# Mixture-of-experts, attention, mixture-of-experts: the last batch's shared expert moved behind the expert blocks, the routing spread over nine steps

### What is the reference?

```python
x = x + 0.5 * ffn(layernorm(x))
x = x + attention(layernorm(x))
x = x + 0.5 * ffn(layernorm(x))

def ffn(xf):                                   # (tokens, 256)
    scores = sigmoid(xf @ gate_w.T)            # (tokens, 8)
    topk_w, topk_idx = top_k(scores, 2)
    topk_w = 2.5 * topk_w / (topk_w.sum(-1) + 1e-20)
    shared_out = silu(xf @ shared_wg.T) * (xf @ shared_wu.T) @ shared_wd.T
    h = silu(einsum('td,efd->etf', xf, exp_wg)) * einsum('td,efd->etf', xf, exp_wu)
    all_out = einsum('etf,edf->etd', h, exp_wd)
    picked = all_out[topk_idx, token]
    return shared_out + (topk_w[..., None] * picked).sum(over the two)
```

### What does the change do?

The step loop stops after N_FRONT = 9 steps. The steps 9 to 11 (the shared expert of batch 3) run after the last block, in both phases, on all four compute engines. The result of batch 3 is added in the second phase after the third batch is mixed, in the first phase by VectorE early in attention, from PSUM; the first projection of attention takes other banks for that. The routing chain is laid out over fewer steps: both rounds of `choose` stand in step 3, `mark_slots` and `invert` come earlier. The weight pieces move on GpSimd: none in steps 3 and 4, three after each of the steps 0 to 2, and pieces 2 to 4 wait for the second batch's normalised tokens. The ring of gathered tokens has 8 places and not 12, since batch 3's normalised tokens must stay. `mixed` is loaded in halves of a batch, and the tokens are mixed in such halves.

```diff
@@ -48,11 +48,12 @@
 AT_LOGITS = {1: 1, 2: 2, 3: 3}
-N_SCORES, N_COUNT, N_PLACE, N_INVERT = 3, 5, 6, 8
-TAKES, PUTS = 12, 8
+N_SCORES, N_COUNT, N_PLACE = 3, 5, 5
+N_FRONT = 9
+TAKES, PUTS = 8, 8
 FIRST_PIECES = 5
-STORE_AFTER = {6: 1, 7: 2, 8: 3}
-SPLIT_AFTER = {0: (5, 6), 1: (7, 8), 2: (9, 10), 3: (11, 12), 4: (13, 14), 7: (15,), 8: (16,), 9: (17, 18)}
+STORE_AFTER = {7: 1, 11: 2, 13: 3}
+SPLIT_AFTER = {0: (5, 6, 7), 1: (8, 9, 10), 2: (11, 12, 13), 5: (14,), 6: (15, 16), 7: (17, 18)}
 CONSTS = NT // TT * 16
@@ -122,12 +123,12 @@
 
-def mix_tokens(dve, nc, tokens, both, weights, mixed_upto, mix_done, tokens_done):
-
-    for i in range(TT):
+def mix_tokens(dve, nc, tokens, both, weights, mixed_upto, mix_done, tokens_done, tiles=TT):
+
+    for i in range(tiles):
         nc.vector.scalar_tensor_tensor(tokens[:, i, :], both[:, i, 0:D], weights[:, 0, i:i + 1], tokens[:, i, :],
                                        ALU.mult, ALU.add).then_inc(mix_done, 1)
-    for i in range(TT):
+    for i in range(tiles):
         dve.wait_ge(mix_done, mixed_upto + i + 1)
...
@@ -453,18 +454,20 @@
                 for c in range(1 if first else NCH):
-                    sp.dma_start(landing_of(c).rearrange("p (a b) -> p a b", b=2 * D),
-                                 mixed[c * 2 * S:(c + 1) * 2 * S, :].rearrange("(i p w) d -> p i (w d)", p=P, w=2))\
-                        .then_inc(mixed_loaded[c], 16)
+                    for h in range(2):
+                        own = slice(h * TT // 2, (h + 1) * TT // 2)
+                        sp.dma_start(landing_of(c).rearrange("p (a b) -> p a b", b=2 * D)[:, own, :],
+                                     mixed[(2 * c + h) * S:(2 * c + h + 1) * S, :]
+                                     .rearrange("(i p w) d -> p i (w d)", p=P, w=2)).then_inc(mixed_loaded[2 * c + h], 16)
                 if not first:
                     for c in range(1, NCH):
-                        sp.wait_ge(tokens_done, c)
+                        sp.wait_ge(tokens_done, 2 * c)
                         sp.dma_start(out_rows[c - 1], x[:, (c - 1) * TT:c * TT, :]).then_inc(stored, 16)
...
                 else:
-                    sp.wait_ge(tokens_done, NCH)
+                    sp.wait_ge(tokens_done, 2 * NCH)
                     sp.dma_start(out_rows[NCH - 1], x[:, (NCH - 1) * TT:, :]).then_inc(stored, 16)
@@ -525,21 +528,22 @@
                 for n in range(FIRST_PIECES):
+                    if n == 2:
+                        pool.wait_ge(xt_done, 2 * TT)
                     split_piece(n)
-                for n in range(N3):
+                for n in range(N_FRONT):
                     split_hidden(n)
-                    if n == N3 - 2:
-                        gather(0)
-                        gather(1)
                     for m in split_after(n):
                         split_piece(m)
-                for j in range(2, TAKES):
+                for j in range(TAKES):
                     gather(j)
...
                         gather(j + TAKES)
+                for n in range(N_FRONT, N3):
+                    split_hidden(n)
 
@@ -560,6 +564,8 @@
                     act.wait_ge(g_done, n + 1)
+                    if n == N_FRONT:
+                        act.wait_ge(bh_done, NB)
                     if n >= 2:
@@ -569,6 +575,8 @@
                     act.wait_ge(hid_done, n + 1)
+                    if n == N_FRONT:
+                        act.wait_ge(bdown_done, NB)
                     if n >= NSH:
@@ -590,7 +598,7 @@
                     if j < 2:
-                        act.wait_ge(down_done, N3)
+                        act.wait_ge(down_done, N_FRONT)
                     else:
@@ -628,7 +636,7 @@
                         split_piece(m)
-                split_hidden(N3 - 1)
+                split_hidden(N_FRONT - 1)
                 split_turned(0)
@@ -649,6 +657,9 @@
                 save_block(NB - 1)
+                for n in range(N_FRONT, N3):
+                    silu(n)
+                    split_hidden(n)
 
@@ -708,6 +719,8 @@
                     pe.wait_ge(hlo_done, n + 1)
+                    if n == N_FRONT:
+                        pe.wait_ge(by_done, NB)
                     if f == 0 and c >= 1:
@@ -752,7 +765,7 @@
                     if j == 0:
-                        pe.wait_ge(silu_done, N3)
+                        pe.wait_ge(silu_done, N_FRONT)
                     if j >= 2:
@@ -772,7 +785,7 @@
                     if j == 0:
-                        pe.wait_ge(sum_done, NCH)
+                        pe.wait_ge(sum_done, NCH - 1)
                     if j >= 2:
@@ -787,10 +800,13 @@
                 logits(0)
-                for n in range(N3):
+                for n in range(N_FRONT):
                     gate(n)
...
                         turn_tokens(*AT_GATE[n])
+                    if n == N_FRONT - 1:
+                        invert(0)
+                        invert(1)
                     up(n)
@@ -798,17 +814,17 @@
                         down(n - LAG)
+                    if n == N_COUNT:
+                        count()
                     if n == N_SCORES:
...
                             turn_logits(c)
-                    if n == N_COUNT:
-                        count()
-                    if n in (N_INVERT, N_INVERT + 1):
-                        for g in range(2):
-                            invert(2 * (n - N_INVERT) + g)
-                for n in range(N3 - LAG, N3):
-                    down(n)
-                    turn_taken(n - N3 + LAG)
+                invert(2)
+                down(N_FRONT - 2)
+                invert(3)
+                down(N_FRONT - 1)
+                turn_taken(0)
+                turn_taken(1)
 
@@ -826,6 +842,12 @@
                 block_down(NB - 1, experts[NB - 1])
+                for n in range(N_FRONT, N3):
+                    gate(n)
+                    up(n)
+                    if n > N_FRONT:
+                        down(n - 1)
+                down(N3 - 1)
 
@@ -961,6 +983,8 @@
                     dve.wait_ge(silu_done, n + 1)
+                    if n == N_FRONT:
+                        dve.wait_ge(bh_turned, NB)
                     if n >= 2:
@@ -979,7 +1003,7 @@
                     if j < 2:
-                        dve.wait_ge(hlo_done, N3)
+                        dve.wait_ge(hlo_done, N_FRONT)
                     else:
@@ -1016,7 +1040,9 @@
                     dve.wait_ge(made, MADE + 2)
-                for n in range(N3):
+                for n in range(N_FRONT):
+                    if n == N_FRONT - 1:
+                        mark_slots(2)
                     hidden(n)
@@ -1029,24 +1055,21 @@
                     if n == N_SCORES:
-                        choose((0,))
+                        choose((0, 1))
                     if n == N_SCORES + 1:
-                        choose((1,))
                         weigh()
-                    if n == N_PLACE - 1:
+                    if n == N_PLACE:
                         place_tokens()
-                    if n == N_PLACE:
+                    if n == N_PLACE + 1:
                         list_blocks()
-                    if n == N_PLACE + 1:
                         mark_slots(0)
+                    if n == N_PLACE + 2:
                         mark_slots(1)
-                    if n == N_PLACE + 2:
-                        mark_slots(2)
-                        mark_slots(3)
                         find_owners()
                     if n == N_PLACE + 3:
-                        list_tokens()
-                add(NCH - 1)
+                        mark_slots(3)
+                list_tokens()
+                add(NCH - 2)
 
@@ -1061,14 +1084,23 @@
                                                 ALU.subtract).then_inc(attn_lo, 1)
+                for n in range(N_FRONT, N3 - 1):
+                    hidden(n)
                 for c in range(1 if first else NCH):
-                    dve.wait_ge(mixed_loaded[c], 16)
-                    dve.wait_ge(sum_done, NCH)
-                    own = slice(c * TT, (c + 1) * TT)
-                    mix_tokens(dve, nc, x[:, own, :], landing_of(c).rearrange("p (a b) -> p a b", b=2 * D),
-                               weight[:, :, own], c * TT, mix_done, tokens_done)
+                    dve.wait_ge(sum_done, c + 1)
+                    for h in range(2):
+                        if c == 0 and h == 1:
+                            hidden(N3 - 1)
+                        dve.wait_ge(mixed_loaded[2 * c + h], 16)
+                        own = slice(h * TT // 2, (h + 1) * TT // 2)
+                        at = c * TT + h * TT // 2
+                        tiles = slice(at, at + TT // 2)
+                        mix_tokens(dve, nc, x[:, tiles, :], landing_of(c).rearrange("p (a b) -> p a b", b=2 * D)[:, own, :],
+                                   weight[:, :, tiles], at, mix_done, tokens_done, TT // 2)
+                    if c == 2:
+                        add(NCH - 1)
                     if first:
```

(32 more changed lines are left out.)

### What does the profiler show before the change?

One profiled execution on the slowest core, in us unless ns is written; L12 is line 12 of the kernel. 1 busy time (PEld: TensorE's weight loads), 2 busy tenths in 40 slices (PEclk: granted clock), 3 DMA queues, 4 the chain that ended last, 5 costly groups with the idle time before them and its releaser, 6 DMA issues. The chain is left out here.

```text
span 712.2 us, 13001 instructions
## 1 busy us (share of the span) xinstructions
PE 563.4 (79%) x4506; PEld 445.0 (62%) x4506; DVE 422.5 (59%) x1052; ACT 296.4 (42%) x696; POOL 302.8 (43%) x295
## 2 busy tenths in 40 slices
PE   3597979999806659998998989977469797999950
PEld 1366869899705537666557656644247686999940
DVE  5948934555447497846764773702894873544427
ACT  3363325555402206626453561652327233555520
POOL 5265687777608522100200100000425577777740
PEclk9799999999956858999999999968779999999985
DMA  8343123353316896605712750000224203333338
GB/s 254 90 125 92 46 63 109 98 185 99 100 70 193 223 248 174 101 3 176 151 32 90 180 91 2 3 1 0 71 89 122 62 1 88 105 104 103 107 118 310
DMA packets 49709, 76.15 MB, mean 107 GB/s; under 512 B 7312, under 2 KB 29520, under 8 KB 49616
## 3 DMA queue, kind: packets, MB, share of 16 engines
q1 hardware_dynamic: 38448, 47.93, 22.9%
q0 software_dynamic: 10688, 27.28, 14.8%
q10 hardware_dynamic: 512, 0.13, 0.1%
HBM read 46.28 MB, written 29.10 MB: 106 GB/s over the span
## 5 line engine op out<-in xcount | busy, mean ns | idle before, releaser
L1746 DVE TENSOR_REDUCE peak<-psum 128x1 f32<-128x512 f32 x224 | 90.7, 482 | 22.1 <-PE psum L1469 21.6
L1456 PE MATMUL psum<-kx,qx 63*128 63x256 f32 (+2 forms) x256 | 85.5, 415 | 7.0 <-DMA qx<-extended_qk 2.5
L1469 PE MATMUL psum<-mask_b,ident_b 64*128 64x128 bf16 x1024 | 76.8, 231 | 0.9 <-issue 0.9
L1211 POOL DMA_DIRECT2D qx<-extended_qk x16 | 9.4, 592 | 149.8 <-DMA extended_qk<-qklo 137.7
L1369 ACT ACTIVATE probs<-psum 128x896 f32<-128x896 f32 x64 | 58.8, 919 | 22.6 <-PE psum L1469 22.5
L1504 PE MATMUL psum<-qx,kx 64*128 64x512 f32 (+1 forms) x128 | 56.2, 476 | 13.6 <-DMA qx<-neg_peak 5.9
L1456 PEld LDWEIGHTS psum<-kx,qx 63*128 63x128 f32 x256 | 42.4, 199 | 17.0 <-DVE peak L1746 3.9
L1469 PEld LDWEIGHTS psum<-mask_b,ident_b 64*128 64x128 bf16 x1024 | 40.1, 100 | 19.2 <-issue 9.0
L120 PE MATMUL psum<-a_eguhi,a_xnlo 128*128 x156 | 48.5, 353 | 3.2 <-DVE a_xnlo L976 1.5
L120 PE MATMUL psum<-b_eguhi,b_xnlo 128*128 x156 | 47.8, 348 | 3.3 <-DVE b_xnlo L976 1.5
L1591 PE MATMUL psum<-probs,vx 128*32 128x128 f32 (+3 forms) x512 | 44.0, 499 | 1.6 <-DVE peak L1746 1.0
(11 more groups left out here) (362 smaller groups left out, 1817.7 us busy)
## 6 DMA issues: line engine op xcount, KB each, us to landing
extended_qk<-qkhi SPq DMA_DIRECT2D x32, 256.0 KB, 6.0
kx<-extended_qk SPq DMA_DIRECT2D x16, 384.0 KB, 5.6
qx<-extended_qk POOLq DMA_DIRECT2D x16, 384.0 KB, 9.0
extended_qk<-qklo SPq DMA_DIRECT2D x16, 256.0 KB, 6.8
probs<-mixed SPq DMA_DIRECT2D x3, 1024.0 KB, 15.3
raw<-in_wg SPq DMA_DIRECT2D x16, 176.0 KB, 2.5
raw<-in_wu SPq DMA_DIRECT2D x16, 176.0 KB, 2.6
raw<-in_wd SPq DMA_DIRECT2D x16, 176.0 KB
```

The lines of the kernel that those rows point to most:

```text
L1211: eng.dma_start(dst.bitcast(F32), extended_qk[b % 2, n, feats].rearrange("(h d) g c -> (d g) h c", d=HD))\
L1456: pe.matmul(psum[:, bank, col:col + keys], qx[q // 2 % 2][u][rows, j, i * P:(i + 1) * P], kx[q // 2 % 2][u][rows, j, 0:keys], start=col == ...
L1469: last[t] = pe.matmul(out, ident_b[half_of(t), h, :], mask_b[half_of(t), h, which, :], start=False, stop=h == 1, skip_group_check=True)
L1746: last = nc.vector.reduce_max(peak[:, at:at + 1], psum[:, ring[m % len(ring)], col:col + (i + 1) * P], AX_X)
```

### How long did it take before?

| of the profiled execution | |
|---|---|
| its own time, and its span | 713.98 us, 712.2 us |
| TensorE matmul busy | 563.4 us, 79% |
| VectorE busy | 422.5 us, 59% |
| ScalarE busy | 296.4 us, 42% |
| GpSimd busy | 302.8 us, 43% |
| granted TensorE clock, mean | 0.9 |
| first ffn phase: front, blocks, tail | 0 to 101 us, to 195, to 213 us |
| attention | 213 to about 497 us |
| second ffn phase: front, blocks, tail | to about 594 us, to 687, to 712 us |

### What was predicted before the run?

It took each ffn phase to be bounded by a chain: VectorE's routing, first gather, 39 blocks, last scatter, reload, mixing. The sum was 716.5 - 20 + 3 - 1.5, about 698 us, between 689 and 708 us.

### Did it help?

The kernel now needs 0.97% more time.

The changed kernel takes 722.26 us (median of 20 runs, 717.56 to 725.8) against 714.68 us (20 runs) of the kernel before in the same comparison: a ratio of 1.0097, 95% interval 1.0076 to 1.0118. It is slower by about 7 us, where 18.5 us less were forecast. Its profiled execution spans 719.3 us (before: 712.2).

A forecast was written before the change was run, and what follows sets the result against it.

The forecast's parts named there:

- the blocks start 10 us earlier in each phase: Front of each ffn phase: wait, hid products and slow-downs removed, less about 2 us; blocks about 10 us earlier, 20 us together.
- this comes through to the end in full: From the blocks' start to the end: the sum subtracts the whole 20 us, with no term for the blocks' length.
- the moved steps cost 3 us where they land: Tails: only VectorE's share shows, about 2 us at the second tail, about 1 us in first phase and attention.
- 1.5 us come back: Tails and attention's start: the halved reload and a warmer TensorE may give 1.5 us back.
- the first gather of tokens would no longer wait 6 us for GpSimd's shared work: Front, after `take`: gathers no longer queue behind later steps' low parts on GpSimd, which removes a 6 us wait.
- the chain itself would shorten by about 4 us: Routing on VectorE: slow-downs under GpSimd's pieces go, some 4 us in the chain.
- The instruction that the prediction looked at: Second phase's routing on VectorE: one instruction seen at 2.54 us under GpSimd's pieces, against 0.29 us for the same instruction.
- the steps do fit in it: Tails: three shared steps need about 13 us; TensorE idles 18.13 us in the first, VectorE waits 10.02 us in the second.
- the halved reload: Loading of `mixed` behind the blocks: together with a warmer TensorE it may give back 1.5 us.
- the warmer TensorE: Attention's start: TensorE would be warmer there; with the halved reload this may give back 1.5 us.
- the forecast of the other side: Both phases: `take` no earlier, only 6 us won, late steps outlast the reload by 8 us; 720 us; slower had chance 0.03.

### Why was the prediction wrong?

The prediction said 698 us and faster; the kernel became slower, 722.3 us against 714.7. It added up three things: the blocks start 10 us earlier in each phase, this comes through to the end in full, and the moved steps cost 3 us where they land, of which 1.5 us come back. All three missed. The traces are 7.1 us apart, 25.6 us more than its sum: 14.8 us of this lie in the fronts, 3.9 us in the blocks and 6.9 us in the tails.

**The main cause.** The three shared steps (the shared expert of the last batch, in each phase) were cheap where they stood and are dearer where they went, and the denser schedule that the move brought earned nothing. Before the change the steps ran beside the routing, a serial chain of 35 us on VectorE from the scores to the list `take`, without which no block can start. Leaving the three steps out of the kernel before altogether, with what stood in them drawn up behind the ninth step, made it only 5.2 us faster (ratio 0.9927, interval 0.9892 to 0.9962). Leaving them out behind the blocks made the changed kernel 8.1 us faster (1.0097 to 0.9984), and in the traces the two tails got shorter by 4.4 and 7.2 us. So for these steps the move loses about 3 us. The other 4 us or so of the 7 lie in the new schedule: without the three steps it stands at 0.9984 and the old one at 0.9927. Each of these two parts has an interval of about 4 us either way, so the times alone don't show that the move by itself loses. The traces point the same way: the steps took 9.1 us of fronts, blocks and tails where they stood, and 11.6 us of the tails where they went; and the whole change shows as fronts 2.3 and 2.9 us shorter, blocks 1.2 and 2.7 us longer and tails 2.8 and 5.6 us longer.

**That the blocks would start 10 us earlier in each phase was the step that failed first.** They started 2.3 and 2.9 us earlier. The step had two parts. That the first gather of tokens would no longer wait 6 us for GpSimd's shared work was right: 0.5 us is left, so 5.5 us were won. That the chain itself would shorten by about 4 us was wrong: from scores to `take` it went from 35.3 and 35.2 us to 36.8 and 36.0, and the scores themselves came 1.7 us later in the first phase, and 1.8 us later in the second, counted from the phase's start. GpSimd makes low parts of the weights in pieces, and VectorE's instructions are slower beside them; these slow-downs were moved, not removed. The instruction that the prediction looked at fell from 2.54 to 0.29 us, but in the first round of `choose` the second instruction now meets a piece (2.01 us instead of 0.33), the first of the two instructions on `ids_b` went from 1.46 to 2.44 us, and one on `slot_b` takes 2.68 us. With the last five pieces taken from GpSimd, that `ids_b` instruction was 1.46 us again, yet `take` came only 1.4 to 1.8 us sooner, since the last inversions stand behind `down` steps in TensorE's order; that kernel took 1.001 of the time before. TensorE, idle for 9.3 us in waits on VectorE, was granted 0.76 and 0.84 of full speed in the windows of 10 us in which it should catch up, where it had 1.00 before. That three steps of 4.2 us leave TensorE's front was true, and worth little, because TensorE did not bound this stretch and only waited more for VectorE.

**That the gain comes through in full was wrong by 3.9 us.** Once `take` is there, GpSimd issues 78 indirect transfers at about 1.28 us, 100 us in all, and that is nearly the length of the blocks (102.5 and 100.4 us before, 103.7 and 103.1 after). The sum had no term for them. With 15 gathers off GpSimd the stretch fell to 99.7 us. With eight places for gathered tokens instead of twelve, GpSimd is idle 2.71 us until the first block can be scattered, where before it had gathers to issue; this is as much as the second phase's blocks got longer, though no run changed the places alone.

**"About 2 us, at the second tail, and about 1 us in the first phase" was a term mis-sized about three to four times: 8.1 us by the times, 11.6 us in the traces.** The idle time of TensorE was there, and the steps do fit in it: the last `down` is done by 209.3 us in the first phase, before VectorE is. But the sum priced VectorE's share alone. The low part of the last step is made by GpSimd, and stands in no term, and VectorE is mixing all through this time. In the second phase this low part took 8.29 us instead of 1.3, VectorE then waited 4.14 us for the sum, and the addition took 1.22 us; the `hid` product took 0.68 us, and the first two mixing instructions took 2.01 us instead of 0.88. One more wait on VectorE, so that GpSimd goes first, brought the low part to 1.26 us and the tail from 29.95 to 27.85 us. In the first phase the `hid` product between the halves, slower mixing beside GpSimd (1.92 us for two instructions, alone 0.87) and a later start of attention make 4.4 us.

**Of the 1.5 us to come back, the halved reload earned more and the warmer TensorE nothing.** Without the steps the tails are 1.9 and 1.5 us shorter than in the old kernel without them (15.77 and 22.77 against 17.69 and 24.29 us). TensorE's first eight transpositions in attention took 1.94 us before and after, at a granted clock of 0.50 in both.

**What the forecast of the other side had.** It named a `take` that comes no earlier and late steps that outlast the reload, with 720 us. `take` came 3.3 us later in the first phase and 2.7 us in the second, counted from the phase's start, and the tails got longer, by 2.8 and 5.6 us and not by 8. So the direction and nearly the total were there, but its parts, 6 us won and 8 us lost in each phase, were both too large; slower had 3 chances in 100.

**Between the routing and the blocks these steps would cost most.** With the new schedule kept and the three steps put back ahead of the blocks, right behind the routing, the kernel took 1.0341 of the time before. The same three steps cost 5.2 us beside the routing, 8.1 us behind the blocks and 25.5 us between the two (1.0341 - 0.9984). I had expected 1.003 to 1.007 there. So a schedule that packs the routing does better with the steps behind the blocks than right behind the routing, and the packing is what the move has to be paid with; here the packing earned no shorter chain.

What stays open: how the 4 us of the schedule divide between the denser early pieces, the later scores and the ring of eight (no run undid one of these alone), and why attention starts 2.65 us after VectorE's last instruction and 5.7 us after TensorE's last matmul. That gap on VectorE is 0.38 us before the change and when the late steps are left out, so it goes with their nearness to the section's end. The Trainium skill, page "Runtime: NRT & Kernel Launch", section "Instruction fetch mechanics", says that a taken branch out of the window of fetched instructions stalls the engine until its page is loaded; no run here shows that this is it.

### What carries over to other kernels?

Before taking work out of a stretch, find what bounds the stretch: work that runs beside a longer serial chain on another engine is worth little there (5.2 us for six steps here, of 4.2 us each), whatever its engine's busy share says. Before putting work into an idle stretch, look at every engine that it needs and at what the others do to it meanwhile, not only at the one with the largest gap. And an in-order queue that issues one transfer per item, at 1.28 us each, is a bound of its own, which hardly shows as waits elsewhere: TensorE waited only 4.8 us for gathered tokens in the 103 us of the second phase's blocks.

### What did the runs show of the hardware?

VectorE's mixing instructions (two operands in SBUF) held up a GpSimd subtraction for 8.29 us, beside nine pairs of them of 0.87 us a pair that followed one another without a pause until 707.3 us; the subtraction ended at 708.4 us, and a single wait on VectorE made it 1.26 us. The Trainium skill, page "SBUF — State Buffer", section "Who interferes with whom", states that such an instruction contends with a GpSimd instruction that reads SBUF, and that the one that comes later is blocked. The trace agrees, and adds that in a dense run of VectorE's instructions GpSimd did not get through between two of them. By contrast the issue of an indirect transfer on GpSimd took 0.94 to 1.00 us in the changed kernel, with three exceptions of up to 1.07, beside VectorE's work in the blocks.

TensorE's granted clock fell in a stretch where it mostly waited (0.76 with 3.69 us busy in 10), and the next 10 us still had 0.84: a wait on another engine is paid a second time by slower matmuls behind it. In the last part of the second tail, after TensorE had been idle for 8.40 us, the granted clock was 0.50, the lower of its two levels (1.2 and 2.4 GHz), and a `down` matmul took 0.41 us instead of 0.28.
